# Delta rule: the output projection moved to the start of the next half, the diagonal behind the last correction's first products

## The edit

The output projection of tile w_ goes from its own half (between the two groups of level 4) to the next half, behind the first group of level 0 and ahead of the gates' projection. The gate product of VectorE (`keep_out`) goes with it, behind `decays(x, 1)`. The diagonal of tile y goes behind the first group of level 4, where the projection was. In `end` the projection of the tile before, and its product, are made first. Nothing that is computed changes.

```diff
@@ TensorE @@
         def end(w_):
+            project_out(w_ - 1)
             read_v(w_)
             corrected(w_, None)
             solve(w_)
@@
         def half(w_, x, y):
             z_and_level(w_, x, 0)
+            if w_ is not None and after_first(w_):
+                project_out(w_ - 1)
             if y is not None:
                 project_gates(y, range(DP))
             if w_ is not None:
@@
             g_and_gt(w_, x, 3)
             if y is not None:
                 level_zero(y)
+            z_and_level(w_, x, 4)
+            if y is not None:
                 diagonal(y)
-            z_and_level(w_, x, 4)
-            if w_ is not None:
-                project_out(w_)
             g_and_gt(w_, x, 4)
@@ VectorE @@
         def end(w_):
+            keep_out(w_ - 1)
             subtract(w_)
             normalise_y(w_)
             keep_out(w_)
@@
             decays(x, 1)
+            if w_ is not None and after_first(w_):
+                keep_out(w_ - 1)
             keep_pt(x, 1)
             scale(x, 1)
             add_g(x, 0)
@@
             add_gt(x, 4)
-            if w_ is not None:
-                keep_out(w_)
             if y is not None:
                 diagonal(w_, y)
                 decays(y, 0)
```

## The program it belongs to

```
q, k = q / (norm(q) + 1e-6), k / (norm(k) + 1e-6)
def step(carry, ins):
    ...
    alpha = where(active > 0, sigmoid(at + asp * spike), 1)
    beta  = sigmoid(bt + sum(spike * bsp)) * active
    s = s * alpha[..., None]
    pred = einsum('bhk,bhkv->bhv', kt, s)
    s = s + (beta * kt)[..., None] * (vt - pred)[:, :, None, :]
    out = einsum('bhk,bhkv->bhv', qt, s)
y = y * rsqrt(mean(y * y) + EPS) * head_norm_w
y = x + (y @ Wo) * gate
```

## Baseline

| what | us |
|---|---|
| median of 3 runs | 2259.16 (2258.86 to 2266.79) |
| span of the profiled execution | 2261.2 |
| TensorE matmuls busy | 1988.1 (88%) |
| VectorE busy | 1507.2 (67%) |
| ScalarE busy | 1132.1 (50%) |
| GpSimd busy | 661.2 (29%) |
| delta stage, 1090 to 1290 of the span: TensorE / VectorE busy | 190.55 / 161.82 of 200 |
| delta stage, 1490 to 1690: TensorE / VectorE busy | 192.13 / 155.52 of 200 |

### Its profile

How to read it: one execution, slowest core, us unless ns; L and a number is a source line. 1 busy time by engine, 2 the same in 40 slices (tenths; PEclk the granted TensorE clock), 3 DMA queues, 4 the chain that set the end, 5 groups by cost and what they waited for, 6 DMA issues and landing times. The chain is left out here.

```text
span 2261.2 us, 93148 instructions
## 1 busy us (share of the span) xinstructions
PE 1988.1 (88%) x41935; PEld 1451.5 (64%) x41995; DVE 1507.2 (67%) x3186; ACT 1132.1 (50%) x1977; POOL 661.2 (29%) x603
## 2 busy tenths in 40 slices
PE   4899997799877698878999999999999987988998
PEld 2566665555535484237888888888888874456446
DVE  7999984466567735676887777778777774344114
ACT  1334444466676775664555555555555543244324
POOL 5766761111120001203443334433333332001000
PEclk8999999899988999978999999999999997996999
DMA  3000000000000001000000000000000001002001
GB/s 96 3 3 3 3 3 2 6 3 3 2 3 13 1 2 32 0 0 3 5 4 4 5 4 4 5 4 4 5 4 5 4 5 52 0 1 75 1 0 38
DMA packets 34589, 23.34 MB, mean 10 GB/s; under 512 B 14857, under 2 KB 30161, under 8 KB 34194
## 3 DMA queue, kind: packets, MB, share of 16 engines
q1 hardware_dynamic: 34194, 17.38, 2.9%
HBM read 15.27 MB, written 2.10 MB: 8 GB/s over the span
## 5 line engine op out<-in xcount | busy, mean ns | idle before, releaser
L1747 PE MATMUL psum<-dr_kq,dr_kSq 64*64 64x64 f32 x6144 | 231.8, 224 | 10.6 <-issue 3.3
L1747 PEld LDWEIGHTS psum<-dr_kq,dr_kSq 64*64 64x64 f32 x6144 | 203.7, 137 | 47.6 <-issue 35.7
L1747 PE MATMUL psum<-dr_GT,dr_Y 64*64 64x32 f32 x5120 | 188.3, 221 | 9.9 <-issue 9.0
L1753 PE MATMUL psum<-dr_G,dr_CT 64*64 64x32 f32 x5120 | 192.0, 223 | 1.4 <-issue 1.0
L2069 ACT ACTIVATE dr_Y<-psum 128x256 f32<-128x256 f32 x160 | 62.9, 393 | 258.8 <-PE psum L1753 257.3
L1747 PEld LDWEIGHTS psum<-dr_GT,dr_Y 64*64 64x64 f32 x5120 | 170.8, 136 | 14.3 <-issue 9.8
L2161 POOL TENSOR_TENSOR dr_kSq<-dr_kSq,dr_decay 128x256 f32<-128x256 f32 x128 | 110.3, 861 | 222.7 <-PE psum L1747 220.0
L1753 PEld LDWEIGHTS psum<-dr_G,dr_CT 64*64 64x64 f32 x5120 | 171.0, 137 | 2.6 <-issue 2.5
L2362 DVE COPY_PREDICATED dr_PT<-dr_level_masks,psum 128x256 f32<-128x256 uint32 x192 | 102.2, 532 | 89.8 <-PE psum L1747 89.6
L1753 PE MATMUL psum<-dr_Y,dr_GT 64*64 64x32 f32 x4096 | 148.2, 219 | 9.2 <-issue 7.9
L1753 PEld LDWEIGHTS psum<-dr_Y,dr_GT 64*64 64x64 f32 x4096 | 139.7, 137 | 17.4 <-issue 11.8
(11 more groups left out here) (386 smaller groups left out, 5540.6 us busy)
## 6 DMA issues: line engine op xcount, KB each, us to landing
topk_w<-in_L_ffn_w_dram SPq DMA_DIRECT2D x16, 256.0 KB, 5.8
attn_w_x_rows<-in_x_dram SPq DMA_DIRECT2D x4, 512.0 KB, 5.3
out_dram<-store_rows SPq DMA_DIRECT2D x4, 512.0 KB, 3.6
dout_w<-in_L_attn_Wff_dram SPq DMA_DIRECT2D x3, 256.0 KB, 3.0
attn_w_rows<-in_L_attn_Wq_dram SPq DMA_DIRECT2D x1, 256.0 KB, 5.4
attn_w_rows<-in_L_attn_Wk_dram SPq DMA_DIRECT2D x1, 256.0 KB, 4.8
attn_w_rows<-in_L_attn_Wv_dram SPq DMA_DIRECT2D x1, 256.0 KB, 4.2
attn_w_rows<-in_L_attn_Wo_dram SPq DMA_DIRECT2D x1, 256.0 KB, 3.5
```

The source lines that it names most:

```text
L1747: last = nc.tensor.matmul(out(r), lhsT(r), rhs(r), start=True, stop=True)
L1753: last = nc.tensor.matmul(out(HALVES[1 - j]), lhsT(r), rhs(r), start=True, stop=True)
```

## A guess before measuring

The prediction took TensorE to bound the delta stage, with VectorE following with some slack. It summed 2259 + 12 (later value reads) + 1 (stage end), rounded down to 2271 us for halves with more VectorE slack, range 2256 to 2281.

## On the chip

Run time went up by 0.8%.

| | before | changed |
|---|---|---|
| median of 17 runs | 2265.70 us | 2284.74 us |
| lowest to highest | 2252.26 to 2283.94 | 2268.93 to 2297.77 |
| span of the profiled execution | 2261.2 | 2285.1 |
| delta stage, from its first matmuls for beta to the last projection | 1001.1 to 1889.9 | 1002.1 to 1912.9 |

The ratio is 1.008, 95% interval 1.0056 to 1.0103: slower, by about 18 us. The two traces agree up to the delta stage within 1 us; the stage itself is 22 us longer (910.8 against 888.8).

A forecast was written before the change was run, and what follows sets the result against it.

The forecast's parts named there:

- the diagonal leaves, level 4's first group waits 0.25 us for the sum into G: TensorE, last correction: without the diagonal ahead, its first group waits about 0.25 us for VectorE's sum, cancelling the changeover saving.
- the value read waits for the gate product in its new place, and this decides: Next half: the product follows VectorE's last decays, so the read starts about 0.4 us later, 31 times, 12 us.
- one changeover fewer saves about 0.2 us: TensorE: the output projection joins the gates' projection, and one changeover pair fewer may save an estimated 0.2 us per half.
- at the end of the stage one projection and product lose their cover, 1.4 us: End of the delta stage: one projection and its product are no longer covered by other work, costing 1.4 us once.
- The rival in the forecast: Product ready before the value read; only saved changeovers count, 31 times 0.25 us, shorter VectorE tail: 2247 us; faster: chance 0.14.

## Looking back

### Why the prediction had the direction right and the size and the cause wrong

Forecast was 2271 us, 12 us slower, with 2281 as the upper bound; measured were 2284.74 us against 2265.70, 18 us slower (ratio 1.008, 1.0056 to 1.0103). Some 6.5 us of the miss is the base, since the kernel before took 2259.16 us in the three runs that were known and 2265.70 in all 17. The rest is the loss per half: forecast 0.4 us, measured 0.77 us at the median over 25 halves.

**The main cause.** Moving the output projection makes the loss. Behind level 3 TensorE has a point that it can't pass early: the first group of the next half needs the CT product of VectorE (the next tile's first matmul result times a mask, `keep_ct(y, 0)`), which ends 7.66 us behind the start of the values' matmuls in the changed kernel (7.65 before) and hands over in 0.15 us, and GpSimd's G, which ends at 7.54 (all times here, where nothing else is said, are medians over 25 halves, counted from those matmuls). Before, this group started at 8.14 us, 0.3 us behind that bound, and the output projection of 1.1 us filled TensorE's time ahead of it. The change takes the projection from ahead of the bound to behind it. Ahead of it only 0.29 us come back (the group starts at 7.85). Behind it 1.06 us are added: from the group to the value read are 3.28 us instead of 2.22. Of these some 0.85 are the projection, with the changeovers that it saves (3.07 us where nothing waits for the gate product), and 0.2 the wait for the gate product. That is 1.06 less 0.29, the 0.77 us.

With the projection moved alone the kernel took 1.0073 of the time before (1.0041 to 1.0104), the group started at 7.85 and the value read at 11.13, exactly as in the full change; with the diagonal moved alone 1.0009 (0.9972 to 1.0047) and 10.75. The order against the bound was tried by itself: with the last sum into G and the gate product made early on VectorE in both, the projection behind the first group gave a value read at 10.93 us, and ahead of it 10.63, with ratios of 1.0051 (1.0013 to 1.0089) and 1.0020 (0.9990 to 1.0050). With GpSimd's G ahead of its GT besides, the CT product ended at 8.47 us, the group started at 8.62 and the value read at 11.68, ratio 1.0156. No run made the bound earlier by itself; the one that was meant to made it later.

In the changed kernel two things hold this group at the same moment, and the trace names only one. Level 4's first group waited 0.86 us for the sum into G, so the second starts at 6.95 and lasts 0.9 us. The CT product hangs on the same sum on VectorE and ends 3.0 us behind it. Of 29 halves of the trace, 21 have TensorE at the group within 0.1 us of the CT product's handover. In the kernel with the projection moved alone, which has no wait for G, the second group starts at 6.69 and the next half's first group at 7.85 all the same; in 10 of 29 halves TensorE begins it later than its own work would let it, and 0.15 us behind the CT product.

**Step: "the diagonal leaves, level 4's first group waits 0.25 us for the sum into G".** The wait is real and was sized by one boundary, where the sum ended at 4.1 us; at the median it ends at 4.5 us, and the matmul starts 0.15 us behind it. The page of the changed kernel has 18.8 us of such waits, where the forecast's 31 times 0.25 makes 8. For the same reason level 4's second group comes 0.26 us sooner (7.21 to 6.95) and not the 0.7 us of the forecast. It isn't the cause all the same: with the sum made 1.0 us sooner the next half's first group still started at 7.86 us. That kernel also made GpSimd's G 0.27 us later, so up to 0.3 us per half could be gained in the changed kernel by an earlier sum alone; this stays open.

**Step: "the value read waits for the gate product in its new place, and this decides".** It failed as the cause. The chain's length was nearly right: forecast were 6.97 us from the start of the sum into G to the end of the product, measured were 6.76 (4.19 to 10.95). But it was hung on one boundary at which that sum started at 3.68 us, where the median over the halves is 4.09 before and 4.19 after, and the 0.15 us of handover from VectorE to TensorE were not counted; so the read came at 11.13 and not at 10.65. And the wait itself is worth only 0.2 us of the 0.77: with the sum into G early the read started at 10.93 without waiting for the product, and making the product earlier still changed nothing. In its place stands the projection behind the bound, above.

**Step: "one changeover fewer saves about 0.2 us".** Right. The projection takes 1.09 us from its start to the next group between two 64x64 groups, and 1.00 us beside the gates' projection; the gates' projection takes 0.99 instead of 1.09 where nothing holds what follows. The saving is 0.2 us per half, 6 us in all, and is within the 0.77, since the moved work would otherwise have cost more. The Trainium skill, TensorEngine Tiling (Array Packing), Key Properties, says that a change of tiling mode drains TensorE; these two starts agree, at about 0.1 us each way.

**Step: "at the end of the stage one projection and product lose their cover, 1.4 us".** Mis-sized, as far as one occurrence shows: from the last level 4's first group to the last value read are 4.10 us before (1868.99 to 1873.09) and 4.37 changed (1894.81 to 1899.18), 0.3 us more.

**What was not seen.** No step asked what else the first group of the next half waits for. The rival in the forecast (only the saved changeovers count, 2247 us) rests on the same gap: it takes TensorE's work as movable anywhere in the half. The rows of the kernel before show the slack, at the boundary that the forecast read: VectorE's CT products (the second of the two is the one needed), GpSimd's G, and the group:

```profile
1524.25 0.75 DVE L2352 TENSOR_TENSOR dr_CT<-psum,dr_minus_masks 128x256 f32<-128x256 f32 x2
```

```profile
1523.29 1.50 POOL L2191 TENSOR_TENSOR dr_G<-dr_eye,dr_strength 128x512 f32<-128x512 f32 x1
```

```profile
1525.84 0.25 PE L1747 MATMUL psum<-dr_kq,dr_kSq 64*64 64x64 f32 x2
```

CT is ready at 1525.00, the group starts at 1525.84: 0.7 us of slack behind the handover of 0.15. Over 29 halves it is 0.2 to 0.7 us, never as much as the 1.1 us that were taken away.

**What stays open.** The loss per half times 30 is more than the timed difference in every kernel: 23 against 18 us for the change, 12 against 2 (interval -6 to 11) for the diagonal alone, 40 against 35 for GpSimd's new order. In the traces of the change there is no such shortfall in the halves themselves, which are 26.0 us longer over 30; the end of the stage is 4.7 us shorter, in the execution whose granted clock there was 0.90 and not 0.51. The two profiled spans are 24 us apart, inside what single runs scatter (2252 to 2284 us for the kernel before). TensorE's list of waits also has idle time put down to issue alone ahead of its 64x64 matmuls, 33 us from 1100 to 1860 before and 38 us in the changed kernel, at other places in each; such a stall costs nothing where it falls into a wait. Where the difference goes was not tested.

### What to carry to other kernels

In a pipeline that one engine bounds, work of that engine is not free to move: list the points where it waits, or nearly waits, for others, and see on which side of the tightest one the work stands. Moving 1.1 us from ahead of a point with 0.3 us of slack to behind it cost 0.8 us per half here, even when every wait that the trace names afterwards (here the one for G, 18.8 us in all) is another one. Such slack is invisible in a list of waits; it has to be read as the distance between the last producer's end and the consumer's start, over many iterations and not from one.

### What the runs showed of the hardware

- From the end of a VectorE operation in the trace to the first matmul that waited for it pass 0.15 us, in each of the shown cases (G sum 1351.16 to 1351.31 and gate product 1357.47 to 1357.62 in the changed kernel, CT product 1385.35 to 1385.50 with GpSimd's G ahead of its GT).
- VectorE's copy of 64x8 elements from SBUF to SBUF took 0.74 us instead of 0.17 us when GpSimd's scaling had started 0.14 us before it, and ended 0.03 us behind GpSimd's end (1381.83 and 1381.80). The Trainium skill, SBUF — State Buffer, Who interferes with whom, says that a VectorE instruction in a two-port mode contends with GpSimd, and that whoever issues first keeps the shared ports for the whole instruction while the other is blocked. This row agrees, if the copy ran in such a mode, which the trace doesn't name. Together with a scaling on VectorE that took 1.49 us while GpSimd made GT, instead of 0.70 (there GpSimd's own scaling beside it took 1.30 us instead of 0.85), this turned a reordering on an engine that is busy 29% of the time from a ratio of 1.0051 into 1.0156.
- Two 128x128 groups side by side on TensorE save about 0.1 us at each edge against the same groups between 64x64 ones (0.96 and 0.985 us for diagonal and projection instead of 1.05 and 1.09).
